# Filling the query and key slots from split parts in SBUF instead of from DRAM, with a new timetable

## The chip, the cores and the metric

The kernel runs on one core of one Trainium2 chip. The metric is the device time of one execution in microseconds. Five engines run their own instruction streams and meet at semaphores: TensorE (PE in the profile), VectorE (DVE), ScalarE (ACT), GpSimd (POOL) and SyncE (SP), which here only issues transfers.

## The reference

A small language-model tower over 128 sequences of 128 tokens with 256 features: an embedding with a normalisation, attention with 16 heads of 16 features and relative positions, and a gated feed-forward block. Cut to what matters here:

```python
q, k, v = (proj(Wq), proj(Wk), proj(Wv))              # [b, head, 128, 16]
rel = clip(l - m, -64, 64) + 64
content = einsum('bhld,bhmd->bhlm', q, k)
rel_k   = einsum('bhld,lmd->bhlm', q, Ek[rel])
rel_q   = einsum('bhmd,lmd->bhlm', k, Eq[rel])
logits  = (content + rel_k + rel_q + einsum('lmd,lmd->lm', Eq[rel], Ek[rel])) / 4
attn    = softmax(logits)
out     = einsum('bhlm,bhmd->bhld', attn, v) + einsum('bhlm,lmd->bhld', attn, Ev[rel])
h = h + out
xr, xk = mu * x + (1 - mu) * x_prev                   # one mu each; x = layernorm(h)
h = h + sigmoid(xr @ Wr.T) * (square(relu(xk @ Wk.T)) @ Wv.T)
```

## The kernel before

**Tiling.** The 128 sequences are worked on in 32 groups of four. Each group goes through a list of some 60 named steps: embedding and first norm (`fetch`, `gather`, `position`, `type`, `stats0`, `root0`, `apply0`, `gamma`, `beta`), second norm (`stats1`, `root1`, `apply1`, `turn1`), projections (`k`, `q`, `v`), relative terms (`relq`, `relk`, 16 steps each), logits and softmax (`logits`, `centre`, `probT`, `exp_out`, 16 each), weighing of the values (`weigh` and `turn` with their evictions, four each, and `weigh_rel`), `combine` and `residual`, and the feed-forward part (`stats2`, `root2`, `apply2`, `turn2`, `mix_r`, `scale_k`, `mix_k`, `gate`, `key`, `square`, `value`, `store`).

**The order of the work.** `TIMETABLE` gives each step a first time, a distance between its repeats, and their number. A group starts `LEN` = 30 units after the one before. All steps of all groups are sorted by time, and each engine runs its share in that order. The times decide nothing but this order: an engine goes on as soon as its semaphores allow. About four groups are in flight, so that in one stretch TensorE does logits of one group, the feed-forward part of the group before it and the projections of the next. Below, a name with a number in brackets is one repeat: logits[4] is the fifth logits step (one head, four sequences), and steps of two repeats do a half each.

**Split parts and slots.** q and k are needed in more precision than one bfloat16 number has. After the projection each half (128 features of 256) is split into three bfloat16 parts: ScalarE copies the rounded product (`k_first`), VectorE takes it from the product in PSUM (`k_left`), ScalarE copies again (`k_second`), VectorE writes the third part (`k_third`); the same for q. The attention products want these parts in another layout: 16 partitions (the features of a head) for each of six slots, and heads, tokens and sequences along the free dimension. Tiles `ks`, `qs` and `kc` hold six slots each; `kc` is a copy of k with sequences and tokens exchanged, which ScalarE makes in one instruction for each half (`k_turn`). `BLOCKS` says which part goes into which slot; it names three blocks with two, one and three slots.

**The way through DRAM.** SP writes each half of the parts to DRAM in one transfer of 384 KB (`parts_to_dram`), waits until it has landed, and loads the slots from there, one transfer for each block of 128, 256 or 384 KB with rows of 8 KB (`parts_to_slots`). This makes 6 stores and 18 loads for each group. `relq` waits for all of `ks`, `relk` for all of `qs`, and `logits` for the half of `kc` that it needs. q and k use the same tile `parts`, so `q_first` waits until the store of k has landed and `k_turn` is done.

**What else hangs together.** `logits` fill PSUM banks 1, 2 and 3 in turn and VectorE empties them in the fused add and maximum of line 833; GpSimd subtracts the maximum (`centre`, line 547), TensorE transposes (`probT`, banks 4 and 5 in turn), ScalarE takes the exponential (line 656). `weigh` and `turn` use bank 0 in turn, so each `weigh` waits until VectorE has emptied the `turn` ahead of it (`turn_out`, line 843). The values' relative term goes out to DRAM (`weigh_rel_out`) and comes back in another layout (`orel_load`); VectorE's `combine` (line 856) waits for it, and stands ahead of logits[0] of the next group in VectorE's order. `mix_r` (line 874) waits for both halves of `turn2_out` (lines 569 and 678). `RK_ON_SCALAR` and `RQ_ON_SCALAR` say which of the 16 evictions of `relk` and `relq` ScalarE does; VectorE does the others.

Of the kernel before, what the change touches and what calls it, by code (L numbers as in the profile page):

```python
# [24 lines left out]
ALU = mybir.AluOpType  # L25
# [27 lines left out]
    stats0=(-32.0, 0, 1),
    root0=(-32.2, 0, 1),
    apply0=(-29.3, 0, 1),
    gamma=(-31.1, 0, 1),
    beta=(-30.2, 0, 1),
    stats1=(-28.4, 0, 1),
    root1=(-24.4, 0, 1),
    apply1=(-27.6, 0, 1),  # L60
    turn1=(-23.0, 0.4, 2),
    turn1_out=(-21.8, 0.2, 2),
    k=(-20.8, 0.7, 2),
    k_first=(-21.6, 2.6, 2),
    k_left=(-21.3, 0.9, 2),
# [39 lines left out]
    key_out=(56.5, 3.3, 2),
    square=(58.3, 1.7, 2),
    value=(60.9, 0.8, 2),
    value_out=(61.7, 0.3, 2),
    store=(61.3, 0, 1))
# [11 lines left out]
def tower_kernel(nc, ids, types, word, pos, typ, gamma, beta, wq, wk, wv, eq, ek, ev,  # L121
                 wr_t, wk_t, wv_t, mu_r, mu_k, out):
    ctx = ExitStack()
    with ctx:
# [214 lines left out]
        def _(sp):  # L339
# [43 lines left out]
            def parts_to_dram(g, e, dram, use, out_done, in_done):  # L383

                if e == 0 and past(g):
                    sp.wait_ge(in_done, 16 * SLOTS * g)
                    apart(sp)
# [3 lines left out]
                sp.dma_start(dram.rearrange("k (c p) t -> c p k t", p=P)[e],  # L391
                             parts3[:, :, e * TOK:(e + 1) * TOK]).then_inc(out_done[e], 16)

            def parts_to_slots(g, i, dram, slots, k_side, out_done, in_done):

                row = TOK * H // CT
                e, (base, n, q0, dq, k0, dk) = i // len(BLOCKS), BLOCKS[-1 - i % len(BLOCKS)]
                first, step = (k0, dk) if k_side else (q0, dq)
                sp.wait_ge(out_done[e], 16 * (g + 1))
                apart(sp)  # L400
                sp.dma_start(slots[base * HD:(base + n) * HD, e * row:(e + 1) * row],
                             bass.AP(dram.tensor, (first * D + e * P) * TOK,
                                     [[row, HD], [step * D * TOK, n], [1, row]])).then_inc(in_done, 16)
# [7 lines left out]
            def k_third(g, e):  # L411
                parts_to_dram(g, e, k_dram, "k", k_out, k_in)
# [704 lines left out]
```

## Time and profile before

| | |
|---|---|
| time, median of 3 runs | 2167.35 us (2160.02 to 2167.61) |
| the profiled execution: its own time | 2164.51 us |
| its span in the profile | 2162.7 us |
| mean granted TensorE clock | 0.988 of full speed |
| PE busy | 2018.9 us, 93% |
| DVE, ACT, POOL busy | 69%, 68%, 54% |
| DMA queue of SP (q1) | 273322 packets, 297.22 MB, 56.9% of 16 engines |

Busy time is the time in which an engine had an instruction of its own under way. The ends of matmuls are modelled, so gaps of PE below some tenths of a microsecond don't show. A wait is put down to the semaphore that came last. Times in a timeline are microseconds from the start of the span; one group period in the middle of the run is looked at, from 889 to 954 us.

### The profile page before, as it was taken

How to read it: one execution, taken by the hardware profiler on the slowest of the kernel's cores; microseconds unless marked ns; L12 is line 12 of the kernel's file. 1: busy time of each engine (PE TensorE's matmuls, PEld its weight loads, DVE VectorE, ACT ScalarE, POOL GpSimd, SP SyncE). 2: the span in 40 equal slices, each digit the busy share in tenths (PEclk: the TensorE clock that was granted, in tenths of full speed). 3: DMA queues.
4: the chain of work that ended last, by engine and by line, in shares of the span. 5: the costliest groups of instructions: out<-in, count | busy, mean ns of one | idle time of the engine just before them, and what ended most of it. 6: DMA issues, size and time to landing. Idle time of an engine off the chain costs nothing. (4 is left out here: it accounts for less than half of the span.)

```text
span 2162.7 us, 76204 instructions
## 1 busy us (share of the span) xinstructions
PE 2018.9 (93%) x29954; PEld 1641.9 (76%) x29954; DVE 1500.5 (69%) x6267; ACT 1469.2 (68%) x2594; POOL 1168.4 (54%) x1289
## 2 busy tenths in 40 slices
PE   2789999999999999999999999999999999999994
PEld 0677877877887787877787787787787777787783
DVE  4567677867676876676877677776767776677662
ACT  3566767776776776676776676776676766676752
POOL 4554566554466564456565456565446555456330
PEclk9899999999999999999999999999999999999997
DMA  4765566756666755666756566765666766566721
GB/s 132 175 149 142 144 152 167 172 143 151 136 151 160 181 146 139 138 153 155 182 150 151 133 150 149 179 162 143 142 139 153 172 155 148 134 146 150 169 55 50
DMA packets 279821, 318.87 MB, mean 147 GB/s; under 512 B 160378, under 2 KB 252714, under 8 KB 260906
## 3 DMA queue, kind: packets, MB, share of 16 engines
q1 hardware_dynamic: 273322, 297.22, 56.9%
q0 software_dynamic: 6144, 16.79, 3.5%
q8 instruction: 239, 3.92, 0.8%
q14 instruction: 116, 0.95, 0.2%
HBM read 187.99 MB, written 125.85 MB: 145 GB/s over the span
## 5 line engine op out<-in xcount | busy, mean ns | idle before, releaser
L547 POOL TENSOR_TENSOR rq<-rq,mx 128x512 f32<-128x512 f32 x512 | 531.6, 1063 | 120.8 <-DVE mx L833 120.0
L833 DVE CUSTOM_DVE_ANT_0 rq<-ps,rq 128x128 f32<-128x128 f32 x2048 | 455.7, 284 | 19.6 <-PE ps L910 18.2
L910 PE MATMUL ps<-ident,rk 128*128 128x128 f32 x2048 | 405.7, 278 | 0.0
L999 PE MATMUL ps<-kc,qs 96*128 96x128 bf16 x2048 | 381.2, 223 | 15.1 <-DVE mx L833 14.1
L510 POOL DMA_INDIRECT rows<-in_word,idt x128 | 146.8, 1147 | 444.1 <-PE ps L910 367.8
L656 ACT ACTIVATE rk<-ps 128x512 f32<-128x512 f32 x512 | 318.7, 646 | 87.8 <-PE ps L910 86.0
L910 PE MATMUL ps<-ident,rq 128*128 128x128 f32 x2048 | 305.0, 274 | 15.2 <-POOL rq L547 15.0
L910 PEld LDWEIGHTS ps<-ident,rk 128*128 128x128 f32 x2048 | 294.6, 144 | 28.4 <-issue 27.4
L999 PEld LDWEIGHTS ps<-kc,qs 96*128 96x128 bf16 x2048 | 231.5, 114 | 59.3 <-issue 34.3
L910 PEld LDWEIGHTS ps<-ident,rq 128*128 128x128 f32 x2048 | 238.7, 141 | 47.1 <-issue 22.9
L569 ACT ACTIVATE parts<-ps 128x512 bf16<-128x512 f32 x256 | 148.3, 592 | 184.7 <-DVE ps L790 114.7
L760 DVE BATCH_NORM_STATS2 bn<-hid 128x6 f32<-128x256 f32 x128 | 48.2, 420 | 255.5 <-POOL hid L539 255.5
L1045 PE MATMUL ps<-rk,avt 128*16 128x64 f32 x8192 | 178.9, 244 | 9.2 <-issue 9.0
L813 DVE COPY rq<-ps 128x512 f32<-128x512 f32 x256 | 161.9, 684 | 35.5 <-PE ps L971 31.0
L971 PE MATMUL ps<-ks,eqw 99*128 99x64 bf16 x4096 | 166.7, 193 | 21.0 <-DMA ks<-k_dram 15.1
L569 ACT ACTIVATE rq<-ps 128x512 f32<-128x512 f32 x256 | 145.3, 597 | 58.2 <-PE ps L971 56.4
L971 PEld LDWEIGHTS ps<-ks,eqw 99*128 99x128 bf16 x4096 | 144.6, 98 | 53.0 <-issue 19.8
L569 ACT ACTIVATE rk<-ps 128x512 f32<-128x512 f32 x352 | 176.8, 683 | 1.3 <-PE ps L983 1.2
L1045 PEld LDWEIGHTS ps<-rk,avt 128*16 128x16 f32 x8192 | 155.8, 102 | 17.7 <-issue 12.4
L856 DVE TENSOR_TENSOR h<-ot,orel 128x512 f32<-128x512 f32 x64 | 64.9, 1055 | 149.9 <-DMA orel<-o_dram 149.9
L833 DVE DVE_READ_ACCUMULATOR2_ANT mx<- 128x1 f32 x2048 | 167.2, 82 | 0.0
L493 POOL TENSOR_SCALAR rstd<-mv 128x4 f32<-128x4 f32 x96 | 21.7, 226 | 246.4 <-DVE mv L766 243.7
(85 smaller groups left out, 4053.6 us busy)
## 6 DMA issues: line engine op xcount, KB each, us to landing
o_dram<-xrk SPq DMA_DIRECT2D x128, 256.0 KB, 4.0
k_dram<-parts SPq DMA_DIRECT2D x64, 384.0 KB, 2.8
kc_dram<-kparts SPq DMA_DIRECT2D x64, 384.0 KB, 3.6
ks<-k_dram SPq DMA_DIRECT2D x64, 384.0 KB, 5.1
q_dram<-parts SPq DMA_DIRECT2D x64, 384.0 KB, 3.1
qs<-q_dram SPq DMA_DIRECT2D x64, 384.0 KB, 5.7
kc<-kc_dram SPq DMA_DIRECT2D x64, 384.0 KB, 6.5
ks<-k_dram SPq DMA_DIRECT2D x64, 256.0 KB, 4.5
```

The source lines that it names most:

```text
L510: gps.indirect_dma_start(rows[:, b * D:(b + 1) * D], None, word, bass.IndirectOffsetOnAxis(ap=idt[:, b:b + 1], axis=0)).then_inc(words_in, 16)
L547: gps.tensor_tensor(part, part, mx[:, GB * u:GB * (u + 1)].unsqueeze(2).broadcast_to([P, GB, S]), ALU.subtract).then_inc(centred, 1)
L569: return nc.scalar.activation(dst, src, ACT.Copy)
L656: nc.scalar.activation(pt5[:, u].rearrange("p x b y -> p b x y"), ps[bank][:, :].rearrange("p (b x y) -> p b x y", b=GB, y=2), ACT.Exp, sc ...
L760: vec.bn_stats(bn[kind][:, 6 * b:6 * b + 6], src[:, b * D:(b + 1) * D]).then_inc(stats[kind], 1)
L813: vec.tensor_copy(rq3[:, :, RC * c:RC * (c + 1)], ps[bank][:, :].rearrange("p (m n) -> p n m", n=HB)).then_inc(empty[bank], 1)
L833: ins = vec.tensor_tensor_reduce(out=rq3[:, n, :], in0=ps[bank][:, b * S:(b + 1) * S], in1=rq3[:, n, :], scale=1.0, scalar=LOWEST, op0=ALU ...
L856: vec.tensor_tensor(h2[:, TOK * i:TOK * (i + 1)].rearrange("p (b h d) -> p b h d", b=2, d=HD), ot4[:, pair, :, 0:HD], orel4[:, pair, :, :] ...
L910: return mm(dst, src, ident[:, :], is_transpose=True, **kw)
L971: ins = mm(ps[bank][:, i * HB:(i + 1) * HB], eqw[0:KR1, S - 1 - m:TW - m], ks4[0:KR1, :, m, :], start=True, stop=True)
L999: mm(dst, qs4[0:KR, u, :, b], kc4[0:KR, u, b, :], start=True, stop=False)
L1045: ins = mm(ps[bank][32 * j:32 * j + HD, i * HB:(i + 1) * HB], avt[:, (S - 1 - l) * HD:(S - l) * HD], pt5[:, :, l // 2, :, l % 2], start=Tr ...
```

## The change

The stores to DRAM, the three DRAM tensors and their semaphores go. q gets a tile of its own for its parts, `qparts`. Each slot is now one transfer of 128 KB from the parts in SBUF: 128 source partitions of 1 KB for one part and one half, to the 16 partitions of one slot. This makes 36 transfers for each group (12 each for `ks`, `qs`, `kc`) in place of 24. `q_first` no longer waits for `k_turn`. The whole timetable has other numbers, the order of banks for `relk` and `relq` is another, and ScalarE evicts 14 of 16 `relq` and 8 of 16 `relk` (8 and 11 before).

```diff
 TIMETABLE = dict(
...
-    position=(-39.1, 0, 1),
+    position=(-34.5, 0, 1),
...
-    apply1=(-27.6, 0, 1),
+    apply1=(-24.5, 0, 1),
...
-    k_turn=(-17.8, 2.4, 2),
-    k_load=(-15.9, 1.5, 6),
-    q_load=(-6.2, 0.5, 6),
-    kc_load=(-3.4, 2.2, 6),
+    k_turn=(-16.7, 5.7, 2),
+    k_load=(-16.5, 0.6, 12),
+    q_load=(-2.8, 0.1, 12),
+    kc_load=(-13.8, 2.2, 12),
...
-    logits=(9.1, 1, 16),
-    centre=(12.0, 1, 16),
-    probT=(13.1, 1, 16),
-    exp_out=(13.8, 1, 16),
-    weigh=(18.0, 4, 4),
-    weigh_out=(18.4, 4, 4),
-    turn=(19.6, 4, 4),
+    logits=(7.6, 1, 16),
+    centre=(11.3, 1, 16),
+    probT=(11.8, 1, 16),
+    exp_out=(13.4, 1, 16),
+    weigh=(17.0, 4, 4),
+    weigh_out=(18.8, 4, 4),
+    turn=(19.1, 4, 4),
...
-    combine=(38.6, 0, 1),
-    residual=(40.3, 0, 1),
+    combine=(37.5, 0, 1),
+    residual=(40.5, 0, 1),
...
-    turn2=(50.1, 1.6, 2),
-    turn2_out=(51.0, 1.0, 2),
-    mix_r=(51.6, 0, 1),
+    turn2=(48.7, 3.8, 2),
+    turn2_out=(52.0, 1.6, 2),
+    mix_r=(51.1, 0, 1),
...
-    gate=(54.5, 0.6, 2),
-    gate_out=(54.7, 1.8, 2),
-    key=(56.0, 3.3, 2),
+    gate=(53.8, 0.1, 2),
+    gate_out=(53.8, 1.0, 2),
+    key=(55.5, 0.8, 2),
...
-RK_BANK = (5, 4, 2, 3, 1, 0)
-RQ_BANK = (1, 2, 3, 0)
-RK_ON_SCALAR = (1, 2, 3, 5, 7, 9, 11, 12, 13, 14, 15)
-RQ_ON_SCALAR = (0, 1, 5, 7, 9, 11, 13, 14)
+RK_BANK = (5, 1, 4, 2, 3, 0)
+RQ_BANK = (1, 0, 2, 3)
+RK_ON_SCALAR = (2, 3, 6, 8, 9, 12, 14, 15)
+RQ_ON_SCALAR = (0, 1, 2, 3, 4, 5, 6, 7, 8, 9, 10, 12, 13, 15)
...
+        qparts = sb("qparts", [P, NPART * CT * TOK], bf16)
...
-            def parts_to_dram(g, e, dram, use, out_done, in_done):
...
+            def parts_to_slots(e, s, tiles, slots, k_side, in_done):
+
+                base, n, first, step, at_ = next((base, n, k0 if k_side else q0, dk if k_side else dq, s - base)
+                                                 for base, n, q0, dq, k0, dk in BLOCKS if base <= s < base + n)
+                rows_of = slice(base * HD + at_, (base + n) * HD, n)
+                row = TOK * H // CT
+                sp.dma_start(slots[rows_of, e * row:(e + 1) * row].rearrange("p (h t) -> p h t", t=TOK),
+                             tiles[:, first + step * at_, e * TOK:(e + 1) * TOK]).then_inc(in_done[e], 16)
...
             def k_load(g, i):
-                if past(g):
-                    through(g - 1, "relq", NRC - 1)
-                parts_to_slots(g, i, k_dram, ks, True, k_out, k_in)
...
+                e, s = i // SLOTS, i % SLOTS
+                if s == 0:
+                    if past(g):
+                        through(g - 1, "relq", NRC - 1)
+                    split(g, "k", e)
+                parts_to_slots(e, s, parts3, ks, True, k_in)
...
             def q_first(g, e):
-                act.wait_ge(k_turned, CT * g + e + 1)
-                first_part(g, e, "q", k_out, 16 * (g + 1))
+                first_part(g, e, "q", q_in)
```

`split` waits until `k_third` or `q_third` of that half has emptied its bank. The orders that follow from the two timetables, in the stretches that the prediction speaks of (steps of three groups are mixed; -> is the next step of the same engine):

```
A, TensorE  before: logits[0] -> k[0] -> k[1] -> logits[1] -> logits[2] -> q[0] -> logits[3] -> logits[4] -> probT[0]
            after:  logits[0] -> logits[1] -> logits[2] -> k[0] -> k[1] -> q[0] -> logits[3] -> logits[4] -> probT[0]
A, VectorE  before: combine -> k_left[0] -> logits[0] -> k_third[0] -> k_left[1] -> logits[1]
            after:  combine -> logits[0] -> k_left[0] -> logits[1] -> k_third[0]
A, GpSimd   before: gather[0] to [2] -> residual -> gather[3] -> centre[0]
            after:  gather[0] to [3] -> residual -> centre[0]
B, TensorE  after:  probT[5] -> weigh[0] -> logits[10] -> probT[6] -> logits[11] -> turn2[0] -> probT[7] -> turn[0] -> logits[12] -> probT[8]
B, ScalarE  before: exp_out[5] -> apply2 -> q_second[1] -> exp_out[6]
            after:  exp_out[5] -> apply2 -> weigh_out[0] -> k_turn[1] -> exp_out[6]
C, TensorE  before: turn2[1] -> weigh[1] -> logits[13] -> probT[9] -> logits[14] -> probT[10] -> turn[1] -> logits[15] -> probT[11] -> gate[0]
            after:  probT[10] -> turn2[1] -> logits[15] -> probT[11] -> turn[1] -> probT[12] -> gate[0]
D, TensorE  before: turn[2] -> probT[15] -> key[1] -> weigh[3] -> value[0] -> turn[3] -> value[1] -> relq[0]
            after:  key[1] -> probT[15] -> turn[2] -> weigh[3] -> value[0] -> turn[3] -> value[1] -> relq[0]
SyncE       before: store -> fetch -> weigh_rel_out[0] to [3] -> orel_load -> kc_load[3] to [5]
            after:  fetch -> store -> weigh_rel_out[0] to [3] -> orel_load -> kc_load[8] to [11]
Fill, ScalarE  before: k_first[0], k_second[0], k_first[1], k_second[1], k_turn[0], q_first[0], k_turn[1]
               after:  k_first[0], k_second[0], k_turn[0], q_first[0], k_first[1], q_second[0], k_second[1], k_turn[1]
Fill, ScalarE  before: apply1 of the next group stands between relq[1] and relq[5]; after: between relk[9] and relk[12]
VectorE     before: stats1 -> turn_out[3] -> value_out[0] -> value_out[1]; after: value_out[0] -> turn_out[3] -> stats1 -> value_out[1]
```

## Rows read from the trace of the kernel before

**Rows 1.** The page, part 1: busy us, share of the span, instructions.

```profile
PE 2018.9 (93%) x29954; PEld 1641.9 (76%) x29954; DVE 1500.5 (69%) x6267; ACT 1469.2 (68%) x2594; POOL 1168.4 (54%) x1289
```

**Rows 2.** Windows: stretch, length, busy PE, PEld, DVE, ACT, POOL, clock, DMA share, GB/s.

```profile
47.00:61.00 14.00, 0.00 (x0) 0.00 (x0) 6.08 (x17) 5.29 (x9) 3.17 (x6) 0.67 1.05 265
...
893.50:912.30 18.80, 18.70 (x538) 17.03 (x537) 13.32 (x27) 15.33 (x30) 4.82 (x7) 1.00 0.37 88
912.30:958.20 45.90, 44.01 (x402) 33.88 (x400) 33.28 (x168) 30.21 (x52) 31.36 (x34) 1.00 0.77 179
```

**Rows 3.** Waits of PE from 200 to 2000 us: total, times, longest.

```profile
PE ps L910 <- POOL rq L547: 14.7, 28, 1.8
PE ps L999 <- DVE mx L833: 13.1, 20, 1.2
PE ps L929 <- ACT xrk L706: 8.5, 28, 0.3
```

**Rows 4.** Timeline of PE in one period: start, us, instructions, idle before.

```profile
889.52 0.70 PE L929 MATMUL ps<-w_fv,xrk 128*128 128x256 f32 x2 [0.30 <-ACT xrk L706]
...
922.19 0.25 PE L999 MATMUL ps<-kc,qs 96*128 96x128 bf16 x1 [1.16 <-DVE mx L833]
...
923.26 0.66 PE L910 MATMUL ps<-ident,rq 128*128 128x128 f32 x4 [0.19 <-POOL rq L547]
924.44 0.60 PE L910 MATMUL ps<-ident,rq 128*128 128x128 f32 x4
...
954.23 1.13 PE L929 MATMUL ps<-w_fv,xrk 128*128 128x256 f32 x4 [0.31 <-ACT xrk L706]
```

**Rows 5.** Timeline of DVE and POOL from combine to the first centre.

```profile
915.41 2.04 DVE L856 TENSOR_TENSOR h<-ot,orel 128x512 f32<-128x512 f32 x2 [5.70 <-DMA orel<-o_dram]
...
918.58 0.68 DVE L790 TENSOR_TENSOR ps<-ps,parts 128x512 f32<-128x512 f32 x1
...
921.17 0.97 POOL L510 DMA_INDIRECT rows<-in_word,idt  x1
922.15 1.05 POOL L547 TENSOR_TENSOR rq<-rq,mx 128x512 f32<-128x512 f32 x1
```

**Rows 6.** Timeline: a turn step on PE and its eviction on DVE.

```profile
949.93 0.60 PE L910 MATMUL ps<-ident,pv 128*128 128x128 f32 x4
950.57 0.44 DVE L843 COPY ot<-ps 128x272 f32<-128x272 f32 x1 [2.26 <-PE ps L910]
```

**Rows 7.** Timeline around turn2[1]: PE, then ACT, then DVE after mix_r.

```profile
936.33 0.60 PE L910 MATMUL ps<-ident,rq 128*128 128x128 f32 x4
936.77 0.60 PE L910 MATMUL ps<-ident,mrows 128*128 128x128 f32 x4
937.30 1.12 PE L1023 MATMUL ps<-rk,vx 128*17 128x128 f32 x32
...
938.05 0.60 ACT L569 ACTIVATE mixT<-ps 128x512 f32<-128x512 f32 x1
...
940.63 0.28 DVE L833 CUSTOM_DVE_ANT_0 rq<-ps,rq 128x128 f32<-128x128 f32 x1
```

**Rows 8.** Timeline of ACT: relk evictions, k_turn, apply2.

```profile
906.22 5.52 ACT L569 ACTIVATE rk<-ps 128x512 f32<-128x512 f32 x11
...
921.83 1.62 ACT L569 ACTIVATE kparts<-parts 128x1536 bf16<-128x1536 bf16 x1
...
933.03 2.06 ACT L576 ACTIVATE mrows<-h,shift,rstd 128x256 f32<-128x256 f32 x4
```

**Rows 9.** Timeline of the fill: SP, then PE.

```profile
54.89 6.08 SPq L401 DMA_DIRECT2D qs<-q_dram  x6
...
61.61 2.29 PE L971 MATMUL ps<-ks,eqw 99*128 99x64 bf16 x40 [15.13 <-DMA ks<-k_dram]
...
70.59 2.43 PE L971 MATMUL ps<-ks,eqw 99*128 99x64 bf16 x56 [2.73 <-ACT rq L569]
...
81.55 0.22 PE L999 MATMUL ps<-kc,qs 96*128 96x128 bf16 x1
```

More of the change, by code:

```diff
@@ L49 @@
     fetch=(-58.3, 0, 1),
-    gather=(-51.3, 0.6, 4),
-    position=(-39.1, 0, 1),
+    gather=(-51.5, 0.6, 4),
+    position=(-34.5, 0, 1),
     type=(-32.9, 0, 1),
[L53 to L59, printed above, removed]
-    apply1=(-27.6, 0, 1),
[L61 to L65, printed above, removed]
@@ L103 @@
-    gate_out=(54.7, 1.8, 2),
-    key=(56.0, 3.3, 2),
[L105 to L109, printed above, removed]
+    stats0=(-31.2, 0, 1),
+    root0=(-32.9, 0, 1),
+    apply0=(-28.8, 0, 1),
+    gamma=(-29.7, 0, 1),
+    beta=(-28.8, 0, 1),
+    stats1=(-27.8, 0, 1),
+    root1=(-22.2, 0, 1),
+    apply1=(-24.5, 0, 1),
+    turn1=(-23.4, 0.7, 2),
+    turn1_out=(-22.0, 1.4, 2),
+    k=(-19.9, 0.2, 2),
+    k_first=(-19.9, 4.7, 2),
@@ new lines @@
+    k_left=(-21.7, 5.0, 2),
+    k_second=(-19.5, 6.6, 2),
+    k_third=(-20.4, 6.9, 2),
+    k_turn=(-16.7, 5.7, 2),
+    k_load=(-16.5, 0.6, 12),
+    q_load=(-2.8, 0.1, 12),
+    kc_load=(-13.8, 2.2, 12),
+    q=(-19.4, 3.7, 2),
+    q_first=(-15.2, 5.4, 2),
+    q_left=(-16.5, 5.9, 2),
+    q_second=(-14.0, 6.2, 2),
+    q_third=(-14.5, 5.3, 2),
+    relq=(1.8, 0.1, 16),
+    relk=(4.4, 0.1, 16),
+    v=(2.8, 3.5, 2),
+    v_out=(3.5, 5.6, 2),
+    logits=(7.6, 1, 16),
+    centre=(11.3, 1, 16),
@@ new lines @@
+    probT=(11.8, 1, 16),
[3 more added lines that the diff above has]
+    turn=(19.1, 4, 4),
+    turn_out=(19.5, 4, 4),
+    weigh_rel=(32.1, 0.2, 4),
+    weigh_rel_out=(32.2, 0.1, 4),
+    orel_load=(33.3, 0, 1),
+    combine=(37.5, 0, 1),
+    residual=(40.5, 0, 1),
+    stats2=(43.2, 0, 1),
+    root2=(46.3, 0, 1),
+    apply2=(48.6, 0, 1),
+    turn2=(48.7, 3.8, 2),
+    turn2_out=(52.0, 1.6, 2),
+    mix_r=(51.1, 0, 1),
+    scale_k=(53.7, 0, 1),
+    mix_k=(56.2, 0, 1),
@@ L110 @@
+    gate=(53.8, 0.1, 2),
+    gate_out=(53.8, 1.0, 2),
+    key=(55.5, 0.8, 2),
+    key_out=(57.0, 1.2, 2),
+    square=(57.9, 1.6, 2),
+    value=(61.0, 0.1, 2),
+    value_out=(60.4, 2.0, 2),
+    store=(62.1, 0, 1))
 PRODUCT_BANK = dict(turn1=(6, 0), k=(7, 6), q=(0, 7), v=(6, 7),
                     turn2=(6, 7), gate=(6, 7), key=(6, 7), value=(6, 7))
-RK_BANK = (5, 4, 2, 3, 1, 0)
-RQ_BANK = (1, 2, 3, 0)
-RK_ON_SCALAR = (1, 2, 3, 5, 7, 9, 11, 12, 13, 14, 15)
-RQ_ON_SCALAR = (0, 1, 5, 7, 9, 11, 13, 14)
+RK_BANK = (5, 1, 4, 2, 3, 0)
@@ L390, in parts_to_dram @@
                 apart(sp)
[L391 to L403, printed above, removed]
             def through(g, name, arg):
@@ L794, in last_part @@
                 bank = bank_of(use, e)
-                vec.tensor_tensor(part(2, e), product(bank), part(1, e), ALU.subtract).then_inc(empty[bank], 1)
+                vec.tensor_tensor(part(use, 2, e), product(bank), part(use, 1, e), ALU.subtract).then_inc(empty[bank], 1)
             def k_left(g, e):
@@ L976, in relk @@
                 if c == 0:
-                    pe.wait_ge(q_in, 16 * SLOTS * (g + 1))
+                    for landed in q_in:
+                        pe.wait_ge(landed, 16 * SLOTS * (g + 1))
                 bank, n = place("relk", g, c)
```

97 lines of the change are left out of this document (34 added, 63 removed).

## The prediction

> **What bounds the kernel now.** I read the page's busy shares first: TensorE has work under way for 93% of the span [rows 1], no other engine for more than 69%. The windows say where the rest lies. In the middle of the run a group takes 64.7 us (from one start of value[0], 889.52, to the next, 954.23, [rows 4]), and in the two windows of one period PE shows 18.70 of 18.80 and 44.01 of 45.90 us busy, at full clock [rows 2]. So about 2 us of each 64.7 are gaps; all else is TensorE's own work, which this change leaves as it is. The waits of PE give the gaps names [rows 3]: 14.7 us on GpSimd's centre and 13.1 us on VectorE's line 833 in 1800 us, or 28 periods, which is 1.0 us a period; 8.5 us on ScalarE's square ahead of value[0], 0.3 a period. The timeline puts the first two in one place [rows 4]: 1.16 ahead of logits[4] and 0.19 ahead of probT[0]. None of these waits is on a load of q or k. The reader is to see that the trip through DRAM, though it keeps the DMA engines 0.77 busy in the long window [rows 2], is hidden behind other groups' work in every period but the first: only in the fill does PE wait for `ks`, 15.13 us, with DMA share 1.05 (the engines are full) while the parts go out and come back [rows 2, 9].
>
> So the change is worth three things: the fill, once; what the new order does to the 1.3 us of named gaps, 31 times; and what new gaps it makes, 31 times.
>
> **Part 1, stores, loads and SyncE.** Six stores of 384 KB and 18 loads go, 36 loads of 128 KB come. The trace has no load of this shape. The nearest is six loads of q, 256 KB on average, issued in 6.08 us [rows 9], so 1.0 each with full DMA engines; a load of half the bytes I put at 0.6 (bounds 0.5 by bytes, 1.0 if the cost goes by the transfer). 36 x 0.6 = 22 us of SyncE, at most 36, in a period of 64.7. In the order, all loads of a group stand ahead of the store of the group before, except the last four of `kc`, which only logits[8] and later need. In the steady state I cost this part at 0; its cover is the logits stretch, 45.9 us [rows 2], and what is late if the cover goes is the third rival.
>
> The Trainium skill speaks against such splitting: DMA: Bandwidth & Descriptors, section Rules for kernel authors, says to coalesce many small transfers into one large one, and its anatomy of one DMA gives about 2 us fixed and the bytes at 436 GB/s. By that an estimate of 2.3 us for each transfer, one after the other, would make 83 us a period and the queue the bound. The trace does not bear this out for loads in a row [rows 9]: whatever is fixed overlaps.
>
> **Part 2, the fill.** From relq[0] at 61.61 to logits[0] at 81.55 the first group takes 19.9 us [rows 9], although it has no weigh_rel and so less PE work than the same stretch later, 18.8 us [rows 2]; 2.73 of it is a visible wait for a ScalarE that is held by apply1. In the new order apply1 stands behind relk[9]. ScalarE then has 14 evictions of relq, 8 of relk, one of v and apply1 to do. At 0.5 for each eviction (11 took 5.52) and 2.06 for apply1 [rows 8] this is 23 x 0.5 + 2.06 = 13.6 us, up to 14 with PE's latencies. It can't start before apply0 of the second group, which ends near 62 in both orders (k's second half is split some 4 us later, since k_turn[0] with 1.62 [rows 8] and q's first copy now stand ahead of it; that takes most of what the shorter way of k gives). 62 + 14 = 76 against 81.55: -5. Bounds: -8 if apply0 too comes early, +2 if the 24 loads that relk waits for take 1.0 each.
>
> **Part 3, from combine to probT[0].** combine starts when `orel` has landed (5.70 us of waiting, [rows 5]); centre[0] starts 6.74 later, PE's probT[0] 1.1 after that. One gather of 0.97 now leads residual and no longer stands between it and centre[0], so probT[0] comes 1.0 earlier after combine. logits[4] needs logits[1] emptied: three VectorE steps of the split stood ahead (one from 918.58, [rows 5]), now one, which is 2 x 0.6 = 1.2 earlier, the whole gap of 1.16. I take -1.0; bounds -1.5 (1.16 + 0.19 and the hidden start-ups) and 0 (if `orel` lands a microsecond later: fetch moves ahead of store, which helps, but value_out[1] moves behind stats1, which waits for GpSimd; I take these as even).
>
> **Part 4, value[0].** key[1] now has probT[15] and turn[2] behind it before weigh[3], so square is done in time: -0.3; bounds -0.3 and 0.
>
> **Part 5, weigh[3].** It now follows turn[2] directly and shares bank 0 with it. turn[2] started at 949.93, its eviction at 950.57 with 0.44 [rows 6], so bank 0 is free 1.1 us after turn[2] began. Four transposes take PE 0.44 (from 936.33 to 936.77, [rows 7]). The rest, 0.65, is a new gap; before, probT[15] and key[1] lay over it. Bounds 0.5 and 0.7.
>
> **Part 6, gate[0].** It waits for mix_r on both halves of turn2. From ScalarE's start on the second half (938.05) to VectorE's next work (940.63) are 2.6 us, and ScalarE can't start earlier than 0.64 after turn2[1] does (as the eviction in [rows 6]): 3.2 us. Before, eight steps stood between; now PE has turn2[1], logits[15] with probT[11], turn[1] and probT[12]: 0.44 + 1.18 (two probT starts, 923.26 to 924.44, [rows 4]) + 0.44 + 0.44 = 2.5. New gap 0.7; bounds 0 (were PE late there for another reason) and 1.0 (ScalarE still on exp_out[10]).
>
> **Part 7, ScalarE ahead of probT[8].** exp_out[6] must empty bank 4. After probT[5] ScalarE has exp_out[5], apply2, weigh_out[0], k_turn[1], exp_out[6]: 0.5 + 2.06 + 0.5 + 1.62 + 0.5 [rows 8] and 0.2 latency = 5.4. PE has weigh[0], three logits with two probT, turn2[0] and turn[0]: 1.1 + 3 x 0.7 + 2 x 0.44 + 2 x 0.44 = 5.0 [rows 4, 7]. A gap up to 0.4; I take 0.1, since PE is held a little by weigh[0] (bank 0 from q's first half) anyway; bounds 0 and 1.0.
>
> **relq and relk.** ScalarE does three evictions more, VectorE three fewer: with weigh_rel's four and apply1 it has some 16 us of work in 18.8 [rows 2, 8]. It stays covered: 0; bounds 0 and 0.5.
>
> **The sum.** Each period -1.0 - 0.3 + 0.65 + 0.7 + 0.1 = +0.15; times 31 is +5. The fill -5. So 0: 2164.5 for the profiled execution (2162.7 span and 1.8 around it). The runs' median, 2167.35, is 2.9 above it, their lowest 4.5 below. Where PE is late from one gap the next one shrinks; for that I take 0.1 a period off, 3 us: 2161.
>
> **The rivals.**
> First, faster: the new gaps don't show, because PE arrives there already held, and those of the old order do go. Then each period loses 1.0 + 0.3 and gains at most 0.3: -1.0 x 31 - 5 = -36, so 2130; all gaps of [rows 4] gone (0.30 + 1.16 + 0.19 = 1.65) would be 2164.5 - 1.65 x 31 - 8 = 2105. For it: the old gaps are named and their causes moved. Against it: parts 5 and 6 follow from the order and two rows each.
> Second, slower: ScalarE's chain of apply2, weigh_out[0] and k_turn[1] is the place. If it starts only 0.5 us later than probT[5] allows, every such half microsecond passes on to exp_out[6], probT[8], turn2_out and gate[0]. With 1.0 in part 7 and 1.0 in part 6 the period is +1.3, times 31 is 40, less 5: 2200. It decides from 0.4 us of lateness on. For it: before, only q_second stood behind apply2. Against it: ScalarE is busy for 30.2 of 45.9 us [rows 2], so it catches up within some steps.
> Third, slower: the queue becomes the bound. About 25 loads can't leave before the second half of k is split, some 20 us into the logits stretch, and must be out before weigh_rel_out some 35 us later; from 1.4 us for each load on they hold up `orel` and with it combine. At 1.5 that is 25 x 0.1 = 2.5 a period, 2240. By the skill's rule above it would be more. Against it: 1.0 in [rows 9].
> Fourth, the change doesn't shorten the fill (loads of 1.0) and the gaps balance: 2168.
>
> **Chances.** Forecast 0.41 (its own range 2147 to 2176; 0.10 of it faster, 0.27 no change, 0.04 slower); first rival 0.28; second 0.21; third 0.04; fourth 0.06. A difference of 0.5% is about what a measurement of this kernel can tell from none. Faster by more: 0.10 + 0.28 = 0.38; within: 0.27 + 0.06 = 0.33; slower: 0.04 + 0.21 + 0.04 = 0.29. The range reaches from below the first rival's price to the second's: 2115 to 2200; beyond it lie the all-gaps-gone end and the queue.
>
> **What would show it.** Right: period within 0.5 us of 64.7; a gap of about 0.6 ahead of weigh[3] put down to VectorE's ot copy, one ahead of gate[0] put down to mix_r, no gap left ahead of value[0], less than 0.5 ahead of logits[4] and probT[0]; logits[0] of the first group near 76; DMA bytes down by the stores; loads issued in about 0.6. Wrong: no gap at weigh[3] or gate[0] (first rival), gaps at probT[8] put down to line 656 (second), waits for `ks`, `qs` or `orel` that grow (third).

## The result, and the profile after

The changed kernel takes 2189.8 us (median of 6 runs, 2177.81 to 2199.96) against 2165.9 for the kernel before in the same comparison: a ratio of 1.0115, 95% interval 1.0076 to 1.0155. It is slower by about 1.15%. The profiled execution took 2185.47 us with a span of 2183.7, which is 21.0 more than the span before; the granted clock is the same (0.989 and 0.988). The forecast was 2161.0. The measured time lies above the forecast's own range (2147 to 2176) and inside the outer one (2115 to 2200), on the slower side, to which the prediction gave 0.29.

The page's busy shares say what did not happen:

```profile
PE 2013.9 (92%) x29954; PEld 1645.2 (75%) x29954; DVE 1477.0 (68%) x6171; ACT 1496.4 (69%) x2690; POOL 1186.3 (54%) x1289
```

TensorE has the same 29954 instructions and as much work as in [rows 1]; the 21 us are gaps. The waits of PE from 200 to 2000 us (engine, line, releaser: total, times, longest; the last row is of the weight loads) name them:

```profile
PE ps L893 <- POOL rq L529: 36.1, 52, 2.5
PE ps L1008 <- DVE ot L826: 16.9, 27, 0.6
...
PE ps L905 <- DVE xrk L857: 6.3, 27, 0.2
PE ps L893 <- ACT rk L639: 1.1, 4, 0.3
PE ps L984 <- DVE mx L816: 0.9, 3, 0.3
...
PEld ps L912 <- DVE xrk L857: 10.3, 28, 0.4
```

Against [rows 3] (line 893 was 910, 984 was 999, 912 was 929, 816 was 833), the wait for VectorE's logits steps fell from 13.1 to 0.9 and the one on ScalarE's square is gone. The wait for GpSimd's centre grew from 14.7 to 36.1 (52 waits, ahead of probT[0] and of probT[8]), and there are three new ones: weigh[3] (line 1008), key[0] (905) and gate[0] (912). No wait is on a slot of q or k. The timeline of PE shows the places in one period, as [rows 4] did before:

```profile
930.97 0.66 PE L893 MATMUL ps<-ident,rq 128*128 128x128 f32 x4 [0.94 <-POOL rq L529]
...
944.33 0.63 PE L893 MATMUL ps<-ident,rq 128*128 128x128 f32 x4 [0.32 <-POOL rq L529]
...
956.39 1.98 PE L905 MATMUL ps<-xrk,w_fk 128*128 128x512 f32 x4 [0.23 <-DVE xrk L857]
...
960.80 0.60 PE L893 MATMUL ps<-ident,pv 128*128 128x128 f32 x4
962.03 1.12 PE L1008 MATMUL ps<-rk,vx 128*17 128x128 f32 x32 [0.62 <-DVE ot L826]
```

These are probT[0], probT[8], key[0], turn[2] and weigh[3].

The starts of PE's steps in the two traces cut the period into stretches. Each number is a mean over 26 periods, from the sixth start of relq[0] on (us; the last two columns are kernels of the next section):

| stretch on PE | before | after | change | gather[3] late | that, and mix_k early |
|---|---|---|---|---|---|
| relq[0] to logits[0] | 19.15 | 19.34 | +0.19 | 19.49 | 19.46 |
| logits[0] to probT[0] | 10.35 | 9.83 | -0.52 | 9.01 | 8.93 |
| probT[0] to gate[0], after with one probT (0.44) more | 19.02 | 20.10 | +0.64 net | 19.98 | 19.96 |
| gate[0] to key[0] | 5.04 | 5.43 | +0.39 | 5.43 | 5.21 |
| key[0] to weigh[3], after with one probT less | 5.58 | 5.64 | +0.50 net | 5.64 | 5.64 |
| weigh[3] to value[0] | 1.42 | 1.05 | -0.37 | 1.05 | 1.05 |
| value[0] to the next relq[0] | 4.00 | 4.00 | 0 | 4.00 | 4.00 |
| period | 64.56 | 65.39 | +0.83 | 64.60 | 64.25 |

31 x 0.83 = 25.7, and the fill gives 3.6 back: logits[0] of the first group is at 77.97, where [rows 9] have 81.55. That makes 22.1, where the spans differ by 21.0; the first and the last periods are not among the 26.

The fill's gain needs both parts of the change. With the new loads in the old order (first kernel of the next section) logits[0] of the first group is at 81.24, with the old loads in the new order (its second kernel) at 82.93.

### The profile page after: what moved, and what is told of

Same layout as the page of the kernel before. It is cut to its first block and busy times, and to the rows that moved or that the text cites. A ratio compares the mean times of both kernels' runs of the same rounds, so it can differ in the third digit from the quotient of the medians.

```text
span 2183.7 us, 75516 instructions
## 1 busy us (share of the span) xinstructions
PE 2013.9 (92%) x29954; PEld 1645.2 (75%) x29954; DVE 1477.0 (68%) x6171; ACT 1496.4 (69%) x2690; POOL 1186.3 (54%) x1289
## 5 line engine op out<-in xcount | busy, mean ns | idle before, releaser
L893 PE MATMUL ps<-ident,rk 128*128 128x128 f32 x2048 | 401.2, 278 | 0.0
L639 ACT ACTIVATE rk<-ps 128x512 f32<-128x512 f32 x512 | 322.8, 646 | 76.6 <-PE ps L893 76.4
L893 PE MATMUL ps<-ident,rq 128*128 128x128 f32 x2048 | 311.6, 275 | 40.2 <-POOL rq L529 39.0
L551 ACT ACTIVATE rq<-ps 128x512 f32<-128x512 f32 x448 | 244.5, 611 | 24.0 <-PE ps L955 24.0
L1030 PE MATMUL ps<-rk,avt 128*16 128x64 f32 x8192 | 184.7, 244 | 3.8 <-issue 3.5
L551 ACT ACTIVATE parts<-ps 128x512 bf16<-128x512 f32 x128 | 76.0, 594 | 158.1 <-issue 90.7
L1008 PE MATMUL ps<-rk,vx 128*17 128x128 f32 x4096 | 143.3, 279 | 20.2 <-DVE ot L826 20.0
L803 DVE COPY rk<-ps 128x512 f32<-128x512 f32 x256 | 156.1, 682 | 1.0
```

The costliest lines, as they stand in the source:

```text
L551: return nc.scalar.activation(dst, src, ACT.Copy)
L639: nc.scalar.activation(pt5[:, u].rearrange("p x b y -> p b x y"), ps[bank][:, :].rearrange("p (b x y) -> p b x y", b=GB, y=2), ACT.Exp, sc ...
L803: vec.tensor_copy(rk3[:, :, RC * c:RC * (c + 1)], ps[bank][:, :].rearrange("p (l n) -> p n l", n=HB)).then_inc(empty[bank], 1)
L893: return mm(dst, src, ident[:, :], is_transpose=True, **kw)
L1008: ins = mm(ps[bank][32 * j:32 * j + VW, b * S:(b + 1) * S], vx4[:, b, hd, :], pt5[:, hd, :, b, :], start=True, stop=True, tile_position=(0 ...
L1030: ins = mm(ps[bank][32 * j:32 * j + HD, i * HB:(i + 1) * HB], avt[:, (S - 1 - l) * HD:(S - l) * HD], pt5[:, :, l // 2, :, l % 2], start=Tr ...
```

## The experiments

Where a step alone is moved, its start in the order is given in a dictionary that the order reads first (`MOVED.get((name, i), first + apart_ * i)`). All ratios are to the kernel before, run beside each kernel, with 95% intervals.

**The two parts alone.** First the new loads in the old order, then the old stores and loads in the new order:

```diff
 # the changed kernel, with before's TIMETABLE, banks and evicting engines, but
+    k_load=(-15.9, 0.6, 12), q_load=(-6.2, 0.2, 12), kc_load=(-9.0, 2.05, 12),
 # the kernel before, with the changed TIMETABLE, banks and evicting engines, but
+    k_load=(-16.2, 1.0, 6), q_load=(-2.8, 0.1, 6), kc_load=(-7.0, 2.2, 6),
```

> The changed kernel's loads from the parts in SBUF, in the order of work of the kernel before (banks and engines of the evictions too). Theory A (the order of work makes the whole loss, the loads cost nothing in the steady state): the periods stay near the 64.55 us of the kernel before, and only the fill gives something back, so 2160 to 2166 us, ratio to before 0.997 to 1.000. Rival C (36 loads a period instead of 18 hold up their queue or the work that waits for slots): the periods grow toward the 65.36 of the changed kernel and the ratio goes to 1.008 or above, with new waits of TensorE for slots of k or q. Rival B (some other resource paces the loop and the order does not matter): no forecast of its own here, but 1.000 would fit it too.

> The kernel before, with its stores and loads through DRAM, in the new order of work (banks and engines of the evictions too). Theory A (the order makes the loss): the new gaps ahead of weigh[3], gate[0] and key[0] stand here as in the changed kernel, period near 65.4 us, ratio 1.010 to 1.016 (the fill then gives back at most what the later apply1 gives). Rival C (the loads make the loss): the period stays near 64.55, ratio about 1.000, and the gaps are missing or as large as before. If the order was only good with the shorter way of k, waits of TensorE for slots come on top, and the ratio is above 1.016.

The loads alone: 2167.85, ratio 0.9999 (0.9988 to 1.001). The order alone: 2220.24, ratio 1.0232 (1.0209 to 1.0254). So the shorter way of q and k neither gains nor costs in the old order. The new order loses, with the old loads twice as much as with the new: its period is 66.3, with the changed kernel's new waits (first rows of this kernel's list, 200 to 2000 us):

```profile
PE ps L910 <- POOL rq L547: 40.3, 50, 2.3
PE ps L1023 <- DVE ot L843: 16.9, 27, 0.6
```

Rival C falls. What the old loads add to the new order (0.9 us a period, 0.4 of it between turn2[0] and turn2[1]) was not taken further.

**The gathers.** All four late (one behind each of centre[8] to centre[11]), then gather[3] alone, behind centre[11]:

```diff
-    gather=(-51.5, 0.6, 4),
+    gather=(-40.2, 1.0, 4),
 # the other run
+MOVED = {("gather", 3): -37.6}
```

> The changed kernel with the four gathers of the group put behind centre[10] in the order, so that none of them stands between orel's arrival and residual and centre[0] on GpSimd. Theory A: the wait of PE for GpSimd's centre ahead of probT[0] (39.0 us in all, over 57 waits) loses one to two gathers a period, 0.5 to 0.9 us; over 31 periods 15 to 28 us, so 2162 to 2175, ratio to before 0.998 to 1.004. Rival B (closed gaps come back elsewhere in the period): the gap at probT[0] shrinks but that at gate[0] or key[0] grows by as much, and the ratio stays at 1.010 to 1.015. Rival D (combine ends when orel lands, and the gathers only fill time that GpSimd had to wait anyway): the wait for centre stays at 39.

> The changed kernel with gather[3] alone put behind centre[11], into GpSimd's idle time, so that three gathers stand ahead of residual instead of four. Theory A: residual starts some 1.2 us earlier, the stretch from logits[0] to probT[0] falls from 9.83 to about 9.0, and since no centre is pushed onto mix_r (as in the run with all four gathers late) most of it stays: period 64.5 to 64.8, 2160 to 2168, ratio 0.997 to 1.001. Rival B (the chain from turn2 to gate[0] runs on its own time, and PE waits for it there instead): gate[0]'s gap grows from 0.44 to 0.8 or more, period 65.0, ratio 1.005 as with the four gathers late.

All four late: 2177.8, ratio 1.0049 (1.0036 to 1.0062). gather[3] alone: 2160.72, ratio 0.9981 (0.9972 to 0.9991). Moving one gather takes the period back to 64.60, where it was 64.56 before. The timeline of GpSimd from gather[0] to centre[0] shows why; first of the kernel before ([rows 5] have its combine), with VectorE's second step of combine:

```profile
917.38 1.27 DVE L862 TENSOR_TENSOR h<-h,rden 128x512 f32<-128x512 f32 x2
...
913.26 1.10 POOL L510 DMA_INDIRECT rows<-in_word,idt  x1 [13.29 <-PE ps L910]
...
918.14 2.88 POOL L554 TENSOR_TENSOR h<-h,hid 128x512 f32<-128x512 f32 x2 [0.84 <-DVE h L862]
```

Then of the changed kernel:

```profile
922.67 2.04 DVE L839 TENSOR_TENSOR h<-ot,orel 128x512 f32<-128x512 f32 x2 [3.10 <-DMA orel<-o_dram]
924.63 1.29 DVE L845 TENSOR_TENSOR h<-h,rden 128x512 f32<-128x512 f32 x2
...
921.76 1.10 POOL L492 DMA_INDIRECT rows<-in_word,idt  x1 [11.42 <-issue]
923.16 1.41 POOL L492 DMA_INDIRECT rows<-in_word,idt  x1 [0.30 <-issue]
924.88 1.26 POOL L492 DMA_INDIRECT rows<-in_word,idt  x1 [0.30 <-issue]
926.44 0.94 POOL L492 DMA_INDIRECT rows<-in_word,idt  x1 [0.31 <-issue]
927.40 2.53 POOL L536 TENSOR_TENSOR h<-h,hid 128x512 f32<-128x512 f32 x2
929.87 6.02 POOL L529 TENSOR_TENSOR rq<-rq,mx 128x512 f32<-128x512 f32 x6
```

And of the kernel with gather[3] late:

```profile
911.81 1.26 POOL L493 DMA_INDIRECT rows<-in_word,idt  x1 [0.30 <-issue]
913.10 2.49 POOL L537 TENSOR_TENSOR h<-h,hid 128x512 f32<-128x512 f32 x2
915.55 6.02 POOL L530 TENSOR_TENSOR rq<-rq,mx 128x512 f32<-128x512 f32 x6
```

In the changed kernel residual, which needs combine, starts only when gather[3] has ended (927.38), 4.73 after combine's start. In the period shown of the kernel before, residual waited 0.84 for combine, as if the gathers had room ahead of it. That period is not typical. The waits of GpSimd from 200 to 2000 us, of the kernel before and of the one with gather[3] late, show that residual waited for combine in 3 of 28 periods before and in 11 with gather[3] late; the list of the changed kernel has no such row.

```profile
POOL h L554 <- DVE h L862: 2.5, 3, 0.8
```

```profile
POOL h L537 <- DVE h L846: 10.1, 11, 1.8
```

Means over the 26 periods of the table, in us from combine's start:

| from combine's start to | before | after | gather[3] late | all four late |
|---|---|---|---|---|
| gathers ahead of residual | 3 | 4 | 3 | 0 |
| residual | 3.38 | 4.15 | 3.17 | 2.71 |
| centre[0] | 7.07 | 6.63 | 5.80 | 5.55 |
| probT[0] on PE | 8.21 | 7.72 | 6.94 | 6.84 |

With no gather ahead of it residual starts 2.71 after combine. Three gathers held it up by 0.67 before, four hold it up by 1.44 in the changed kernel. Taking gather[3] away brings residual forward by 0.98, a gather's length, and centre[0] by 0.83. In the old order, where gather[3] stands behind residual, the same move (first run under "The old order, repaired" below) brings centre[0] forward by 1.05. So the gather costs about its length on either side of residual. The 0.44 by which centre[0] comes earlier in the changed kernel fits another shift: combine follows gather[0] by 1.6 there and by 1.1 before (medians); this was not tried alone. With gather[3] out of the way, logits[0] to probT[0] falls by 0.82, and the wait for centre from 36.1 to 7.4.

The run with all four late shows what one has to look at beside the gap that closes: that stretch fell by 0.88, but the gap ahead of gate[0] grew, because GpSimd's centres are now later and lie beside mix_r (DVE) ahead of gate[0], whose second half takes 1.22 here, 1.29 on average, instead of the 0.75 of the changed kernel. The wait of PE from 200 to 2000 us, and the timeline of VectorE and GpSimd:

```profile
PE ps L912 <- DVE xrk L857: 21.2, 28, 1.0
```

```profile
1076.80 1.22 DVE L857 SCALAR_TENSOR_TENSOR xrk<-mixT,omur,xrk 128x512 f32<-128x512 f32 x1 [1.49 <-ACT xrk L661]
...
1075.40 2.05 POOL L529 TENSOR_TENSOR rq<-rq,mx 128x512 f32<-128x512 f32 x2
```

**key[0].** position was moved off mix_k; in a later run mix_k was moved off position, on top of gather[3] late:

```diff
-    position=(-34.5, 0, 1),
+    position=(-37.6, 0, 1),
 # the other run, with gather[3] late
-    mix_k=(56.2, 0, 1),
+    mix_k=(51.2, 0, 1),
```

> The changed kernel with position (GpSimd's two additions on 128x512, about 3 us) put behind centre[11], where GpSimd is idle for 2.4 us, and so no longer beside mix_k on VectorE. In the changed kernel mix_k's two steps take 1.78 us each, all of them beside GpSimd's work; in the kernel before half of them stood alone and took 0.74. Theory E (VectorE's two-input steps are slowed by GpSimd's, and position moved onto mix_k): mix_k falls to 0.74 to 1.3 us a step, the wait ahead of key[0] (0.23 in 29 periods) goes, gate[0] to key[0] falls from 5.43 to 5.04 to 5.2, period 65.36 to 65.0 to 65.15, so 2178 to 2184, ratio to before 1.005 to 1.009. Rival (mix_k is late because gate[0] is late, and its length is its own): mix_k stays at 1.78 or key[0] stays late, ratio 1.011.

> The changed kernel with gather[3] late (2160.7, period 64.58) and mix_k right behind mix_r on VectorE, in GpSimd's idle time, nothing else. Theory E (mix_k's two steps wait for GpSimd's position): mix_k from 1.78 to 0.74 a step, the step from weigh[2] to key[0] from 1.34 to 1.05, period 64.3, 2150 to 2153, ratio 0.993 to 0.996. Rival (what is saved comes back at probT[14] or probT[15], whose centres now start behind later logits steps): ratio 0.997 or above.

position moved: 2177.22, ratio 1.0054 (1.0041 to 1.0068). mix_k moved: 2154.05, ratio 0.9956 (0.994 to 0.9972). mix_k's rows on VectorE (times in ns, min/median/max over 330 to 2000 us), of the kernel before, the changed one, position early, and mix_k early:

```profile
L874 DVE SCALAR_TENSOR_TENSOR xrk<-mixT,omuk,xrk x52: 736/1062/1543, 361.8 to 1977.3; 128x512 f32<-128x512 f32 x52
```

```profile
L857 DVE SCALAR_TENSOR_TENSOR xrk<-mixT,omuk,xrk x52: 1770/1781/1785, 361.9 to 1999.2; 128x512 f32<-128x512 f32 x52
```

```profile
L857 DVE SCALAR_TENSOR_TENSOR xrk<-mixT,omuk,xrk x52: 737/1144/1555, 358.6 to 1993.8; 128x512 f32<-128x512 f32 x52
```

```profile
L858 DVE SCALAR_TENSOR_TENSOR xrk<-mixT,omuk,xrk x52: 742/748/754, 357.6 to 1964.3; 128x512 f32<-128x512 f32 x52
```

The same instruction takes 0.75 or 1.78. In both runs the wait ahead of key[0] is gone from PE's list, and gate[0] to key[0] falls from 5.43 to 5.13 and 5.21. Theory E holds, and explains 0.30 or 0.22 of the 0.39 that this stretch grew by; the rest stays open. (The new timetable moved mix_k itself too, from 53.6 to 56.2.) With position early the profiled period fell by only 0.06, since relq[0] to logits[0] took 0.20 more in that execution; the timed runs are lower by more than its trace explains.

**weigh[3] and gate[0].** Two single moves that were to fill these gaps:

```diff
+MOVED = {("turn", 2): 26.75}                                # ahead of probT[15]
 # the other run
+MOVED = {("turn2", 1): 51.05, ("turn2_out", 1): 53.2}       # ahead of logits[14], of exp_out[10]
```

> The changed kernel with one step moved on TensorE: turn[2] ahead of probT[15] instead of behind it, so that probT[15]'s four transposes (0.44 us) lie in the 0.62 us in which weigh[3] waits for bank 0. Theory A: the gap falls to about 0.18, 0.44 less a period, 13 to 14 us in all: 2176, ratio 1.004 to 1.007. Rival B (the period is set elsewhere, closed gaps come back): the gap at weigh[3] falls but one at value[0] or gate[0] grows, ratio 1.009 to 1.013.

> The changed kernel with turn2[1] put ahead of logits[14] on TensorE and its eviction (turn2_out[1]) ahead of exp_out[10] on ScalarE: one logits step with a probT (about 1.1 us) more lies between turn2[1] and gate[0], and ScalarE no longer waits for exp_out[10]'s input first. Theory A: the gap ahead of gate[0] (0.44 a period) goes, and mix_k starts earlier too, which takes some of key[0]'s 0.23: period 64.7 to 64.95, 2166 to 2174, ratio 1.000 to 1.005. Rival: exp_out[10], now some 0.7 us later, holds up probT[12] or the logits behind it, and the gap only changes its name: ratio 1.009 to 1.013.

Both lost: 2193.98, ratio 1.0138 (1.0117 to 1.0158), and 2198.55, ratio 1.0146 (1.0131 to 1.0162). In the first, weigh[3] no longer waits for bank 0 but for exp_out[15], which can't start until probT[15] has run; in the second, turn2[1] waits for the split of q's second half to leave its bank. One row of each kernel:

```profile
1032.92 1.12 PE L1009 MATMUL ps<-rk,vx 128*17 128x128 f32 x32 [0.77 <-ACT rk L640]
```

```profile
953.54 0.63 PE L894 MATMUL ps<-ident,mrows 128*128 128x128 f32 x4 [1.02 <-DVE qparts L779]
```

The gap at gate[0] did close (probT[12] to gate[0] 0.73 to 0.44), for a larger one ahead of it.

**Three repairs at once**:

```diff
+    gather=(-40.2, 1.0, 4), turn=(18.75, 4, 4),
+    gate=(55.1, 0.1, 2), gate_out=(55.3, 1.0, 2), key=(55.9, 0.4, 2),
```

> The changed kernel with three repairs of the order: gathers behind centre[10]; turn[2] ahead of probT[15], so that a probT lies between turn[2] and weigh[3]; the gates behind weigh[2] and key[0] behind probT[14]. Theory A (the loss is the sum of separate gaps, each of which goes with its own cause): per period -0.5 to -0.9 at probT[0], -0.4 at weigh[3], -0.6 at gate[0] and key[0] together, so the period is 63.5 to 63.9 against 65.36, 45 to 58 us in all: 2131 to 2145, ratio to before 0.984 to 0.991. Rival B (the loop is paced elsewhere): the period stays above 64.8, ratio above 1.003, with gaps of new names.

2291.22, ratio 1.0575 (1.0552 to 1.0597), the largest miss. gate[0] had been the work that covered exp_out and turn_out[1] ahead of weigh[2]. With it behind weigh[2], PE stands there (probT[13], then weigh[2]):

```profile
1065.72 0.63 PE L893 MATMUL ps<-ident,rq 128*128 128x128 f32 x4 [1.31 <-ACT rk L639]
1067.55 1.91 PE L1008 MATMUL ps<-rk,vx 128*17 128x128 f32 x32 [1.20 <-DVE ot L826]
```

**key[1] behind turn[2], as in the kernel before**, on top of gather[3] late; then also mix_k early; then also key_out[1] behind exp_out[15]:

```diff
+MOVED = {("gather", 3): -37.6, ("key", 1): 58.0}
 # second: and mix_k=(51.2, 0, 1); third: and ("key_out", 1): 58.9
```

> The changed kernel with gather[3] late, as in the run before (2160.7, period 64.58), and key[1] put behind turn[2], so that it lies over the 0.6 us in which weigh[3] waits for bank 0; the kernel before has these two in that order. Theory A: the step from turn[2] to weigh[3] falls from 1.22 to 0.44, value[0] waits for square again as in the kernel before (weigh[3] to value[0] 1.05 to 1.42): -0.4 a period, 64.2, so 2148 to 2151, ratio 0.991 to 0.994. Rival (probT[15], now earlier by one half of key, waits for its centre, which GpSimd ends only after position): a new wait of up to 1 us ahead of probT[15], ratio 0.997 to 1.005.

> The same with mix_k put right behind mix_r on VectorE, ahead of the logits[14] and logits[15] steps there, into a stretch in which GpSimd stands idle. Theory E (VectorE's two-input steps wait for GpSimd's): mix_k falls from 1.78 to about 0.74 a step, key[0]'s wait of 0.29 goes: period 63.9, 2139 to 2143, ratio 0.987 to 0.990. Rival: turn_out[1], now behind 1.5 us more of VectorE's work, holds up weigh[2], or centre[14] holds up probT[14]: the wait moves, ratio as in the run with key[1] alone or above.

> The kernel of the last two runs of this order (gather[3] late, key[1] behind turn[2], mix_k behind mix_r; 2179.7, period 64.92) with key_out[1] put behind exp_out[15] on ScalarE. In the run with key[1] alone, exp_out[15] started at 958.08, behind a key_out[1] at 957.58 that had waited 1.40 for key[1], and weigh[3], which reads exp_out[15]'s output, at 958.80, 1.25 late. Theory A: that wait goes, value[0] waits up to 0.4 for square instead: period 63.9 to 64.1, 2142 to 2150, ratio 0.988 to 0.993. Rival B (the loop has another floor near 64.5): the gap at weigh[3] goes and logits[4] or probT[0] grows by as much, ratio 0.997 or above.

2180.24 (1.0057, 1.0044 to 1.007), 2179.74 (1.0064, 1.0049 to 1.0079) and 2166.54 (1.0003, 0.9992 to 1.0013). The first two miss by one thing that no list of waits named (the gap is put to "issue"): ScalarE's order. In the first run's timeline exp_out[15] stands behind a key_out[1] that waits for key[1], and weigh[3] needs exp_out[15]:

```profile
957.58 0.60 ACT L683 ACTIVATE xrk<-ps 128x512 f32<-128x512 f32 x1 [1.40 <-PE ps L906]
958.08 0.62 ACT L640 ACTIVATE rk<-ps 128x512 f32<-128x512 f32 x1
...
958.80 1.13 PE L1009 MATMUL ps<-rk,vx 128*17 128x128 f32 x32 [1.25 <-issue]
```

The third run took that wait away (key[1] to weigh[3] 3.14 to 1.81), and half a microsecond of it came back at relq, which now waits for turn_out[3], 11.7 us in 23 waits, and 0.4 at value[0]. The ratio is rival B's, though the waits came at other places than it named.

**The old order, repaired.** gather[3] behind centre[8] and position behind centre[15], in the old order with the new loads; then with two splits of k behind the logits[1] step on VectorE:

```diff
+    position=(-32.95, 0, 1),
+MOVED = {("gather", 3): -39.1}
 # the other run
+MOVED = {("gather", 3): -39.1, ("k_third", 0): -19.88, ("k_left", 1): -19.85}
```

> The order of work of the kernel before with the changed kernel's loads (2167.9, period 64.70), and gather[3], which there stands between residual and centre[0] on GpSimd, put behind centre[8], with position behind centre[15] to leave it time to land. Theory A (a gather of 0.97 us ahead of centre[0], whichever side of residual it stands on, costs its own length at probT[0]): the stretch from logits[0] to probT[0] falls from 10.38 to about 9.4, period 63.7 to 63.9, 2137 to 2144, ratio 0.986 to 0.990. Rival B (in this order something else, the three splits ahead of logits[1] on VectorE, sets the same stretch): less than half of that, ratio 0.993 to 0.999.

> The order of work of the kernel before, the changed kernel's loads, gather[3] behind centre[8] and position behind centre[15] (2152.8, period 64.16, with 13.7 us of waits for line 816's results in 22 periods, 0.6 each), and now k_third[0] and k_left[1] behind the logits[1] step on VectorE instead of ahead of it. Theory A (the prediction's second half of the combine term: logits[4] waits for logits[1], which stands behind three splits of 0.6 us): the wait for line 816 falls to 0.2 a period or less, period 63.6 to 63.8, 2135 to 2143, ratio 0.986 to 0.989. Rival B (the wait comes from combine itself, whose end sets logits[0] and logits[1] whatever stands between): the wait stays above 0.4 a period, ratio 0.992 to 0.995.

2152.84, ratio 0.9931 (0.9919 to 0.9944), the fastest kernel of this study; and 2181.31, ratio 1.0083 (1.0063 to 1.0104). In the first, logits[0] to probT[0] fell from 10.38 to 9.81, 0.57 of the 0.97, and what stays is the wait for VectorE's logits steps ahead of logits[4]. The second run took that away too (logits[0] to probT[0] fell to 9.26), but made a larger one: behind logits[1] the splits stand ahead of logits[2], the step after probT[0] waits for that, and probT[0] to gate[0] grew from 19.16 to 20.32 (the first row is of the first kernel, the second of the second, 200 to 2000 us):

```profile
PE ps L985 <- DVE mx L817: 13.7, 22, 1.2
```

```profile
PE ps L985 <- DVE mx L817: 32.9, 26, 1.7
```

**The evictions of relq and relk** put back in the kernel with gather[3] late (`RK_BANK`, `RQ_BANK`, `RK_ON_SCALAR`, `RQ_ON_SCALAR` of the kernel before):

> The changed kernel with gather[3] late (2160.7, period 64.58, relq[0] to logits[0] 19.49) and with the banks and engines of the relq and relk evictions as in the kernel before, where the same stretch took 19.15. Theory A (the three evictions more on ScalarE and the other banks make the extra 0.2 to 0.35 of this stretch): it falls to 19.15 to 19.3, period 64.25 to 64.4, 2149 to 2156, ratio 0.992 to 0.995. Rival (the stretch differs by the order of weigh_rel among relq and by waits that the trace puts to no one): no change, ratio 0.997 to 0.999, or longer, if the old banks do not fit the new order.

2210.39, ratio 1.0216 (1.0198 to 1.0233): relq[0] to logits[0] grew from 19.49 to 21.21, with 40.2 us of new waits ahead of logits[0] for ScalarE's relk eviction. The old sets don't fit the new order; the cause of that stretch's +0.19 stays open.

## Why the prediction was wrong

The loads and SyncE (part 1) were right: no wait for a slot, and 0.66 to 0.71 us for each load, put at 0.6. SyncE's rows, five loads of k in the fill and eleven of q in a full period, and the profile page's row on all loads of k (the last number is the median time in us from issue to landing):

```profile
44.00 3.28 SPq L385 DMA_DIRECT2D ks<-parts  x5
...
949.52 7.79 SPq L385 DMA_DIRECT2D qs<-qparts  x11
```

```profile
ks<-parts SPq DMA_DIRECT2D x384, 128.0 KB, 3.0
```

3.28 / 5 = 0.66 and 7.79 / 11 = 0.71. The prediction's estimate from the Trainium skill (DMA: Bandwidth & Descriptors) was 2.3 for transfers one after the other; the page gives the figures behind it for a DMA issued from GpSimd. SyncE's loads do not bear it out: a load lands 3.0 after its issue, but the next one is issued after 0.7, so several are under way at once. The third rival is out.

The fill (part 2) gave -3.6, inside its bounds; it was put at -5. As forecast, ScalarE's evictions follow apply0, which ends at 61.8. They last until 77.6 instead of 76, since ScalarE stands 2.5 waiting for PE among them. What the prediction had wrong here is the shorter way of k, of which it expected little: relq[0] starts 4.6 earlier (56.99, [rows 9] have 61.61), and from there to logits[0] the group takes 21.0 instead of 19.9.

```profile
56.99 1.87 PE L955 MATMUL ps<-ks,eqw 99*128 99x64 bf16 x32 [10.47 <-DMA ks<-parts]
...
77.97 0.22 PE L984 MATMUL ps<-kc,qs 96*128 96x128 bf16 x1 [0.40 <-issue]
```

**The step that failed is part 3**, "probT[0] comes 1.0 earlier after combine". It came 0.49 earlier (logits[0] to probT[0]: 0.52). The prediction let the gather that now leads residual cost nothing there. In the period of [rows 5] that looks right, as residual waits 0.84 for combine, but only 3 of 28 periods show such a wait. Three gathers already held residual up by 0.67 on average, so the fourth was added in full: taking it away brought residual forward by 0.98. The run with gather[3] late gave 0.82 more at this place and brought the ratio from 1.0115 to 0.9981. The half about the splits was right as to the wait that went (13.1 to 0.9), and the run with late splits shows that they only stay cheap where nothing behind them is waited for.

Two costs were put at nothing. gate[0] to key[0] took +0.39: the prediction looked at PE's order there and not at GpSimd's and VectorE's, where position and mix_k came to stand beside each other; mix_k's two steps grew to 1.78 each, and key[0] needs mix_k. That makes 0.22 to 0.30 of it. And relq[0] to logits[0] took +0.19, inside the bound of 0.5, for a cause that stays open.

Right were parts 4 and 5: -0.37 for -0.3, and a gap of 0.62 at weigh[3] put down to VectorE's ot copy, for 0.65 (0.50 net in its stretch). Parts 6 and 7 were right only as a sum, +0.64 for 0.8: gate[0]'s gap is 0.3 to 0.4 instead of 0.7, and the one ahead of probT[8] is 0.32 instead of 0.1 and waits for centre, not for exp_out[6]. That the next gap shrinks (-0.1) did not show.

By its own steps: +0.05 a period was forecast, +0.83 came. 0.48 is part 3, 0.39 key[0], 0.19 the relq stage, 0.10 the shrinking, together 1.16; parts 4 to 7 were cheaper by 0.38. The second rival came near the size (2200), but not the place: line 639's waits, on which it rested, are 1.1 us in 1800.

## What to carry to other kernels

Before a step is moved ahead of another on an in-order engine, look up how long the later step waited there, in all periods and not in one: residual waited 0.84 in the one period that was read here, and in 25 of 28 periods no wait shows. Then ask when the moved step may start in the new order. For each step moved, list what runs on the other engines beside its new place, since the same instruction can take twice as long there. A gap on the critical engine is closed only if the next step's inputs, and the eviction queue ahead of them, are early too; most of the repairs tried here closed a gap and found another beside it.

## What was not expected of the hardware

VectorE's scalar_tensor_tensor of mix_r and mix_k (128x512, two inputs in SBUF) took 0.74 to 0.75 us with GpSimd idle, and 0.9 to 1.8 beside one of GpSimd's additions or subtractions of the same shape (at most 3.21, in the run with all gathers late, where it ran into two centres in a row). Beside a gather on GpSimd it did not grow: in the run with all gathers late a first half of mix_r started at 1074.57, 0.14 after a gather of 0.96 (1074.43), and took 0.74. The Trainium skill says it (SBUF — State Buffer, section SBUF: two separate sides): VectorE and GpSimd share a pair of ports under an exclusive lock, which a VectorE instruction with two SBUF inputs needs against a GpSimd one that reads SBUF. The trace agrees. In the changed kernel's timeline mix_k and position stand so:

```profile
952.86 3.48 DVE L857 SCALAR_TENSOR_TENSOR xrk<-mixT,omuk,xrk 128x512 f32<-128x512 f32 x2
...
952.82 2.97 POOL L502 TENSOR_TENSOR rows<-rows,pos 128x512 f32<-128x512 f32 x2
```

mix_k ends at 956.34, 0.55 after position (955.79); the late mix_r of the run with all gathers late ends at 1078.02, 0.57 after the centre beside it (1077.45). So VectorE stands until GpSimd's instruction is over and then has most of its own still to do. GpSimd loses by it too: a half of position took 1.26 to 1.30 in the run with mix_k early, and 1.27 to 1.75 beside mix_k in the changed kernel (median 1.50).
